# Last MLP run: second layer's operands exchanged, third layer in one VectorE operation

## The edit

The first MLP run stays as it is. In the last run:

- The second layer has the hidden activations as its stationary operand (96 samples wide) and the weights `top2[:, k, :]` as its moving operand (256 columns). The result has 96 samples on partitions and 256 hidden units on columns. There are four such matmuls, one for each quarter of the 512 hidden units of the first layer, where there were eight.
- The second layer's bias is put into the accumulator by a matmul of a row of ones with the row of biases, issued behind `mlp_first(1)`'s matmuls.
- ReLU and third layer are one VectorE operation, max(x, 0) times the third layer's weights, summed over the columns.
- Each quarter of the first layer signals on its own, both from TensorE to ScalarE and back.
- The last 96 scores are stored from 96 partitions, one element of each.
- Two more constants are loaded, one of them broadcast to 96 partitions, and there is one more memset.

```diff
+        last = MLP_ROWS[-1][1] - MLP_ROWS[-1][0]
+        ones = sb("ones", [1, last], f32)
+        bias_row = sb("bias_row", [1, N2], f32)
+        top3_row = sb("top3_row", [last, N2], f32)
+        weighted = sb("weighted", [last, N2], f32)
+        last_score = sb("last_score", [last, 1], f32)
+
...
         def mlp_bank(run, layer, m):
             if run:
-                return ps[:, (m, 4, 5)[layer], :]
+                return ps[:, (m, 4)[layer], :]
             return slot((f"mlp {layer}", run))[:, m // 2 if layer == 0 else 0, :]
+
+        def last_out():
+            return ps[0:last, 4, 0:N2]
...
-            for run, (lo, hi) in enumerate(MLP_ROWS):
-                sp.wait_ge(s_made, run + 1)
-                sp.dma_start(out_row[:, lo:hi], score[:, lo:hi]).then_inc(stored, 16)
+            lo, hi = MLP_ROWS[0]
+            sp.wait_ge(s_made, 1)
+            sp.dma_start(out_row[:, lo:hi], score[:, lo:hi]).then_inc(stored, 16)
+            lo, hi = MLP_ROWS[1]
+            sp.wait_ge(last_made, 1)
+            sp.dma_start(out[lo:hi, :], last_score[:, :]).then_inc(stored, 16)
             sp.wait_ge(stored, 16 * len(MLP_ROWS))
...
+                    pe.wait_ge(zeroed, 1)
+                    nc.tensor.matmul(last_out(), ones[:, :], bias_row[:, :], start=True, stop=False)
+
...
+            def last_run():
+                lo, hi = MLP_ROWS[1]
+                n = hi - lo
+                pe.wait_ge(feat1_last, 1)
+                for m in range(N1 // 128):
+                    nc.tensor.matmul(mlp_out_of(1, 0, m), top1a[:, m * 128:(m + 1) * 128],
+                                     feats[:, 0, lo:hi], start=False, stop=True).then_inc(h1_done, 1)
+                for k in range(N1 // 128):
+                    pe.wait_ge(h1_made, 2 + k)
+                    row = nc.tensor.matmul(last_out(), hid1[:, k, 0:n], top2[:, k, :], start=False,
+                                           stop=k == N1 // 128 - 1)
+                row.then_inc(row_made, 1)
...
             for m in range(n - LAG, n):
                 if m == n - 1:
                     mlp_first(1)
                 products(m)
-            for layer in range(3):
-                mlp_layer(1, layer)
+            last_run()
...
+            def last_hidden():
+                n = MLP_ROWS[1][1] - MLP_ROWS[1][0]
+                for m in range(N1 // 128):
+                    act.wait_ge(h1_done, 2 + m)
+                    nc.scalar.activation(hid1[:, m, 0:n], mlp_out_of(1, 0, m),
+                                         ACT.Relu, bias=biast1[:, m:m + 1]).then_inc(h1_made, 1)
...
-                              (biast2[:, :], bt2), (top3[:, :], wt3)):
+                              (biast2[:, :], bt2), (top3[:, :], wt3), (bias_row[:, :], bt2_row),
+                              (top3_row[:, :], wt3_row[0:1, :].to_broadcast([last, N2]))):
...
-            for layer in range(3):
-                mlp_out(1, layer)
+            last_hidden()
...
             nc.vector.memset(top1b[:, :], 0.0)
+            nc.vector.memset(ones[:, :], 1.0)
...
             last_sum(1)
+            dve.wait_ge(row_made, 1)
+            dve.wait_ge(mlp_in, 16 * MLPS)
+            nc.vector.scalar_tensor_tensor(weighted[:, :], last_out(), 0.0, top3_row[:, :], ALU.max, ALU.mult,
+                                           accum_out=last_score[:, :]).then_inc(last_made, 1)
```

More of the change, by code:

```diff
@@ L112, in psum_users, with dlrm_cin_program @@
     return users
-def dlrm_cin_program(nc, dense_t, ids, first_row, tables, w0_a, w0_b, b0, w1_all, b1, wt1, bt1, wt2, bt2, wt3,
-                     sel_bent, sel_slots, copies, out):
+def dlrm_cin_program(nc, dense_t, ids, first_row, tables, w0_a, w0_b, b0, w1_all, b1, wt1, bt1, wt2, bt2, wt3, bt2_row,
+                     wt3_row, sel_bent, sel_slots, copies, out):
     f32, bf16, i32 = mybir.dt.float32, mybir.dt.bfloat16, mybir.dt.int32
@@ L220, in dlrm_cin_program @@
         s_made = sem("s_made")
+        row_made = sem("row_made")
+        last_made = sem("last_made")
         stored = sem("stored")
@@ L224, in dlrm_cin_program @@
         block = ctx.enter_context(nc.Block())
-        CONSTS, BIASES, MLPS = 2, 2, 8
+        CONSTS, BIASES, MLPS = 2, 2, 10
         def rot(t, lo, hi):
@@ L343, in first_of, with mlp_layer @@
                 nc.tensor.matmul(to, top1b[:, ms], feats[:, 1, lo:hi], start=True, stop=False)
-            def mlp_layer(run, layer):
-                lo, hi = MLP_ROWS[run]
+            def mlp_layer(layer):
+                lo, hi = MLP_ROWS[0]
                 n = hi - lo
-                if not run:
-                    take_slot((f"mlp {layer}", run))
+                take_slot((f"mlp {layer}", 0))
                 if layer == 0:
-                    if run:
-                        pe.wait_ge(feat1_last, 1)
                     for m in range(N1 // 128):
-                        if not run:
-                            first_of(run, m)
-                        last = nc.tensor.matmul(mlp_out_of(run, 0, m), top1a[:, m * 128:(m + 1) * 128],
+                        first_of(0, m)
+                        last = nc.tensor.matmul(mlp_out_of(0, 0, m), top1a[:, m * 128:(m + 1) * 128],
                                                 feats[:, 0, lo:hi], start=False, stop=True)
@@ L359, in mlp_layer @@
                 if layer == 1:
-                    pe.wait_ge(h1_made, run + 1)
+                    pe.wait_ge(h1_made, 1)
                     for m in range(N2 // 128):
                         for k in range(N1 // 128):
-                            last = nc.tensor.matmul(mlp_out_of(run, 1, m), top2[:, k, m * 128:(m + 1) * 128],
+                            last = nc.tensor.matmul(mlp_out_of(0, 1, m), top2[:, k, m * 128:(m + 1) * 128],
                                                     hid1[:, k, 0:n], start=k == 0, stop=k == N1 // 128 - 1)
@@ L366, in mlp_layer @@
                 if layer == 2:
-                    pe.wait_ge(h2_made, run + 1)
+                    pe.wait_ge(h2_made, 1)
                     for k in range(N2 // 128):
-                        last = nc.tensor.matmul(mlp_out_of(run, 2, 0), top3[:, k:k + 1], hid2[:, k, 0:n],
+                        last = nc.tensor.matmul(mlp_out_of(0, 2, 0), top3[:, k:k + 1], hid2[:, k, 0:n],
                                                 start=k == 0, stop=k == N2 // 128 - 1)
                     last.then_inc(s_done, 1)
+            def last_run():
[10 more added lines that the diff above has]
+                row.then_inc(row_made, 1)
             pe.wait_ge(consts_in, 16 * CONSTS)
@@ L393, in _ @@
                             mlp_first(0)
-                        mlp_layer(0, MLP_AT.index(p))
+                        mlp_layer(MLP_AT.index(p))
             for m in range(n - LAG, n):
@@ L459, in dense_in, with mlp_out @@
                 nc.scalar.activation(feats[0:DENSE, 1, lo:hi], dense[:, lo:hi], ACT.Copy).then_inc(dense_made, 1)
-            def mlp_out(run, layer):
-                lo, hi = MLP_ROWS[run]
+            def mlp_out(layer):
+                lo, hi = MLP_ROWS[0]
                 n = hi - lo
                 if layer == 0:
-                    act.wait_ge(h1_done, run + 1)
+                    act.wait_ge(h1_done, 1)
                     for m in range(N1 // 128):
-                        last = nc.scalar.activation(hid1[:, m, 0:n], mlp_out_of(run, 0, m),
+                        last = nc.scalar.activation(hid1[:, m, 0:n], mlp_out_of(0, 0, m),
                                                     ACT.Relu, bias=biast1[:, m:m + 1])
@@ L470, in mlp_out @@
                 if layer == 1:
-                    act.wait_ge(h2_done, run + 1)
+                    act.wait_ge(h2_done, 1)
                     for m in range(N2 // 128):
-                        last = nc.scalar.activation(hid2[:, m, 0:n], mlp_out_of(run, 1, m),
+                        last = nc.scalar.activation(hid2[:, m, 0:n], mlp_out_of(0, 1, m),
                                                     ACT.Relu, bias=biast2[:, m:m + 1])
@@ L476, in mlp_out @@
                 if layer == 2:
-                    act.wait_ge(s_done, run + 1)
-                    nc.scalar.activation(score[:, lo:hi], mlp_out_of(run, 2, 0), ACT.Copy).then_inc(s_made, 1)
+                    act.wait_ge(s_done, 1)
+                    nc.scalar.activation(score[:, lo:hi], mlp_out_of(0, 2, 0), ACT.Copy).then_inc(s_made, 1)
+            def last_hidden():
[4 more added lines that the diff above has]
+                                         ACT.Relu, bias=biast1[:, m:m + 1]).then_inc(h1_made, 1)
             act.dma_start(first[:, :], first_row).then_inc(ids_loaded, 16)
@@ L519, in _ @@
                     dense_in(0)
-                    mlp_out(0, 0)
+                    mlp_out(0)
                 if t + 1 < NT:
@@ L526, in _ @@
                 if t == MLP_T:
-                    mlp_out(0, 1)
-                    mlp_out(0, 2)
+                    mlp_out(1)
+                    mlp_out(2)
```

(3 more changed lines are left out.)

## The program it belongs to

```python
e = jnp.stack([tbl_0[ids[:, 0]], ..., tbl_38[ids[:, 38]]], axis=1)   # (2048, 39, 16)

def _cin_layer(h, h0, W, b):
    z = jnp.einsum('bhd,bmd->bhmd', h, h0)
    z = z.reshape(z.shape[0], -1, z.shape[-1])
    y = jnp.einsum('oc,bcd->bod', W, z) + b[None, :, None]
    return jax.nn.relu(y)

y0 = _cin_layer(e, e, W0, b0)                    # 128 outputs
next_hidden, direct0 = y0[:, :64, :], y0[:, 64:, :]
direct1 = _cin_layer(next_hidden, e, W1, b1)     # 128 outputs
z = jnp.sum(jnp.concatenate([direct0, direct1], axis=1), axis=-1)   # (2048, 192)

h = jnp.concatenate([z, dense_ctx], axis=1)      # (2048, 208)
h = jnp.maximum(h @ W_top1 + b_top1, 0.0)        # 512 hidden
h = jnp.maximum(h @ W_top2 + b_top2, 0.0)        # 256 hidden
y = h @ W_top3                                   # (2048, 1)
```

## Where the time went without the edit

| what | value |
|---|---|
| time, three executions | 256.99, 276.01, 278.81 us (median 276.01) |
| profiled execution, its own time | 257.29 us |
| its span, slowest core (all cores) | 255.5 us (249.0 to 255.5) |
| mean granted TensorE clock, by core | 0.966 to 0.983 |
| TensorE matmul busy | 219.2 us, 86% of the span |
| VectorE busy | 155.6 us, 61% |
| ScalarE busy | 44.7 us, 17% |
| chain that ended last, by engine | PE 79%, issue 8%, DVE 5%, DMA 4%, ACT 3% |
| share of the chain, lines 363, 356, 343, 369 | 2%, 1%, 1%, 1% |

### Its profile

The page is one execution under the profiler, slowest core; times in us unless marked ns, Lnnn a source line. Parts: engine busy times, 40 slices in busy tenths (PEclk is TensorE's granted clock), DMA queues, the critical chain, the costliest instruction groups (busy, mean ns, idle before and its releaser), DMA issues.

```text
span 255.5 us, 1689 instructions; the slowest of 8 cores (249.0 to 255.5 us)
## 1 busy us (share of the span) xinstructions
PE 219.2 (86%) x561; PEld 97.9 (38%) x561; DVE 155.6 (61%) x151; ACT 44.7 (17%) x81; POOL 93.5 (37%) x84
## 2 busy tenths in 40 slices
PE   0007979999999980999999999999999999989956
PEld 0002434443444430344344434434443655334525
DVE  3105276569279906954996699867966864754010
ACT  2012041041114011111224110501301041010021
POOL 3877374447656874872887410000000000000000
PEclk9999999999999996599999999999999999999995
DMA  6913403898398959979946996987870000000000
GB/s 129 316 38 72 91 6 66 216 283 297 68 224 262 336 137 262 315 188 281 372 133 131 343 375 204 372 332 224 265 297 0 0 0 3 0 0 0 0 0 0
DMA packets 24471, 42.40 MB, mean 166 GB/s; under 512 B 3545, under 2 KB 5354, under 8 KB 24335
## 3 DMA queue, kind: packets, MB, share of 16 engines
q1 hardware_dynamic: 18676, 37.14, 44.9%
q10 hardware_dynamic: 3227, 4.50, 5.4%
q0 software_dynamic: 2560, 0.66, 4.6%
HBM read 39.49 MB, written 2.80 MB: 166 GB/s over the span
## 4 chain that ended last, share of the span: by engine, by line
PE 79%; issue 8%; DVE 5%; DMA 4%; ACT 3%; ACTq 0%; DVEq 0%
PE ps L325 69%; PE ps L312 4%; DMA sels<-sel_slots 3%; DVE z L560 3%; PE ps L363 2%; PE ps L356 1%; ACT relus L453 1%; DMA copies<-rots 1%; PE ps L304 1%; PE ps L343 1%; DVE feats L584 1%; PE ps L305 1%; PE ps L369 1%; DVE ep L578 1%; ACT hid L467 0%
## 5 line engine op out<-in xcount | busy, mean ns | idle before, releaser
L325 PE MATMUL ps<-z,w1s 128*128 128x512 f32 (+1 forms) x320 | 146.1, 602 | 3.3 <-ACT relus L453 1.8
L285 POOL DMA_INDIRECT rows<-tables,idx x80 | 93.3, 1167 | 54.1 <-DVE z L560 30.5
L560 DVE TENSOR_TENSOR z<-rots,y 128x1024 f32<-128x1024 f32 x70 | 83.7, 1219 | 18.6 <-PE ps L325 17.9
L325 PEld LDWEIGHTS ps<-z,w1s 128*128 128x128 f32 (+1 forms) x320 | 60.1, 191 | 77.6 <-issue 68.0
L325 PE MATMUL ps<-z,w0s 117*128 117x512 f32 x112 | 52.9, 613 | 0.0
L560 DVE TENSOR_TENSOR z<-rots 117x1024 f32<-117x1024 f32 (+1 forms) x20 | 21.3, 1085 | 21.0 <-issue 12.7
L325 PEld LDWEIGHTS ps<-z,w0s 117*128 117x128 f32 x112 | 21.8, 198 | 27.2 <-issue 24.8
L304 PE MATMUL ps<-ep,selb 128*128 128x512 bf16 x8 | 3.5, 432 | 27.6 <-issue 20.9
L560 DVE TENSOR_TENSOR z<-ps,rots 117x1024 f32<-117x1024 f32 (+1 forms) x12 | 12.8, 1089 | 11.5 <-issue 6.0
L560 DVE TENSOR_TENSOR z<-ps,y 128x1024 f32<-128x1024 f32 x10 | 12.2, 1219 | 11.1 <-PE ps L312 10.1
L444 ACT ACTIVATE y<-ps,bias 64x512 f32<-64x512 f32 x16 | 10.9, 680 | 44.4 <-PE ps L325 40.9
(11 more groups left out here) (27 smaller groups left out, 46.1 us busy)
## 6 DMA issues: line engine op xcount, KB each, us to landing
rots<-copies SPq DMA_DIRECT2D x42, 768.0 KB, 10.6
rots<-copies SPq DMA_DIRECT2D x7, 256.0 KB
copies<-rots ACTq DMA_DIRECT2D x7, 234.0 KB
w1s<-w_all SPq DMA_DIRECT2D x1, 1280.0 KB
rows<-tables,idx POOLq DMA_INDIRECT x80
copies<-rots ACTq DMA_DIRECT2D x7, 156.0 KB
sels<-sel_slots ACTq DMA_DIRECT2D x1, 640.0 KB
top<-wt ACTq DMA_DIRECT2D x1, 512.0 KB
```

What stands on the lines that cost most here:

```text
L285: pool.indirect_dma_start(rows[:, t, j * D:(j + 1) * D], None, tables, bass.IndirectOffsetOnAxis(ap=idx[:, at:at + 1], axis=0))\
L325: last = nc.tensor.matmul(accs[layer], weights, z[0:r, n % NZ, c, :], start=first_step and c == 0, stop=final and c == len(chunks(layer, i ...
L560: nc.vector.tensor_tensor(z[0:r, n % NZ, 0:w, :], operand, factor.unsqueeze(1).to_broadcast([r, w, COLS]), ALU.mult).then_inc(z_made, 1)
```

## Timing with the edit

The kernel now needs 8.5% more time.

The first comparison gave 278.8 to 280.5 us for the changed kernel in four executions (median 279.6) against 257.0 to 278.8 us for the kernel before in four (256.99, 258.36, 276.01 and 278.81). The ratio, from two executions of each, was 1.085 with an interval of 1.066 to 1.104. It sets the two short executions of the kernel before against two of the changed kernel in which four of eight cores had a lower TensorE clock. So two different things are in that number: that lower clock, which the kernel before shows too, and a slower end, which comes from the change.

The account below looks back on a forecast made before the run. The end is one chain, each step waiting for the one before: 7.75 us become 4.5, saving 3.2; bias pass 0.5, memset 0.1 and store 0.3 leave 2.3 net off 256.99, predicting 254.7 us, range 252.8 to 257.0.

Parts of the forecast that it names:

- The sum starts from 256.99 us: Whole kernel: net gain of 2.3 us taken off the 256.99 us of the kernel before.
- The second layer restructured saves 3.2 us up to the store: Last MLP run, first layer's matmuls to store issue: 7.75 us become 4.5, which is 3.2 us less.
- The wait for the hidden quarters: Between first and second layer: the 1.13 us wait goes, row passes beginning about 0.1 us after the first layer.
- The clock falls partway through the second layer, so its eight passes take 2.8 us: Second layer: first microsecond at clock 1.0, the rest at 0.5, together 2.8 us for eight passes of 256 columns.
- The 4 us between the last product and the fall of the clock: End of kernel: granted clock fell about 4 us after the last product and was assumed to do so again.
- The VectorE operation costs 0.5 us: After the second layer: operation over 256 columns, half of the 1.01 us for 512, 0.5 with its hand-over.
- The bias pass costs 0.5 us: TensorE before its last product: two records of 256 columns add 0.5 us.
- The memset costs 0.1 us: Ahead of the index addition: one more memset adds 0.1 us.
- The store from 96 partitions costs 0.3 us over the row: Last store: 96 elements from 96 partitions, estimated 0.3 us over the row's 1.5 from issue to span end.
- The prediction's case for a slower kernel: End: clock 0.5 for the whole second layer (0.9 more) and store landing 2.5 us later give 258 us; slower 0.04.

## Review

### Why the prediction was wrong

The measured 279.6 us has two causes. The forecast had 0.3 us for the one and no term for the other. The one that belongs to the change, and makes it slower at an equal clock, is its last store. It writes 96 scores as 96 pieces of 4 bytes into 384 adjacent bytes of DRAM, and from its issue to the end of the span 7.2 us pass where the row took 1.5. That is 5.7 us, at the very end of the chain, against the 2.7 us that the new second and third layers save. On a chip where all cores kept their clock the changed kernel took 261.3 us against 257.45 (ratio 1.0143), which also lies above the forecast range. With 384 bytes sent from one partition to the same place, and all work and waits before it kept, it took 255.6 us.

The larger cause, about 18 us (an estimate, 279.6 less 261.3, from two separate comparisons), is a lower TensorE clock on some cores. Four of eight cores in two executions of the first comparison, two of eight in the other two, had 0.88 on the mean, and in the profiled execution 0.81 from 30 to 188 us, which put their last ReLU 16 to 22 us behind that of the others. The unchanged kernel has it too: in a later execution it took 278.5 us with four cores at 0.87 to 0.88. Two of its four executions in the first comparison took 276.0 and 278.8 us; their clocks are not on record. What lowers the clock in some executions, and in none of 37 executions of this kernel and its variants on one chip, was not found, nor whether the change makes it more frequent. The cores of a pair (0 and 1, 2 and 3, and so on) went down together. The Trainium skill names a third clock level of 13/16 in "TensorE: Matmul & The Clock Gate", section "Seeing it yourself", from a limit on peak current, and says that it takes the whole die. The 0.81 agrees with the level. The profiled execution of the changed kernel, where two of the four cores of each die had it, does not agree with the whole die; in one later execution, with only the last store altered, all four cores of one die had it.

Point by point:

- *The sum starts from 256.99 us.* This was the fastest of three executions of the kernel before, and the other two, at 276.01 and 278.81 us, got no term and no chance. This step failed as well: in the first comparison every execution of the changed kernel was of the long kind.
- *The second layer restructured saves 3.2 us up to the store.* The mechanism was right, the size a little high: 2.7 us. The wait for the hidden quarters went under TensorE's work as forecast.
- *The clock falls partway through the second layer, so its eight passes take 2.8 us.* On the 24 profiled cores of three runs (the changed kernel twice, and once with its last store as a row) they took 2.7 to 3.6 us on twenty. On four the clock stayed full until they were over, and there they took 1.89 us, the 1.9 that the prediction had for a full clock. The 4 us between the last product and the fall of the clock were those of one core: on the eight cores of the kernel before it fell about 2 to 4 us after the last product, and on the twenty about 1.5 to 3.5 us after. On the slowest core of the changed kernel, run where all cores kept their clock, it fell about 2.7 us after, and the passes cost 3.3 us of the chain, 0.5 more than forecast.
- *The VectorE operation costs 0.5 us.* It took 0.42, and 0.48 passed from the end of the second layer to the issue of the store: right.
- *The bias pass costs 0.5 us.* Two records and a slower start of the products behind them cost 0.76: half as much again.
- *The memset costs 0.1 us.* With the two loads and the memset at the start added alone the time was 257.48 against 257.45: nothing.
- *The store from 96 partitions costs 0.3 us over the row.* This step failed. It measured 5.7, nineteen times as much. No run shows the 0.3: the prediction had no row of any store with such pieces and took a small correction to the time of another kind of store. Put into the kernel before by itself, the same kind of store cost even 10.3 us (267.7 against 257.45). The prediction's case for a slower kernel had the right suspect and 2.5 us for it, less than half of what came.

The net forecast was 2.3 us faster. With the store's term put right the same sum gives 3.1 us slower, and with every term as measured 3.7; on the chip where all cores kept their clock it was 3.8.

The Trainium skill, "DMA: Bandwidth & Descriptors", section "Specifications", says that transfers below 512 B are done as a read-modify-write. By that rule alone every one of the small stores would be slow. Here the row of 384 bytes took 1.5 us. With the store sent to a scratch tensor instead, on another chip, 96 single elements 2,048 bytes apart took 1.8, as fast as 96 pieces of 512 bytes (1.9). A read-modify-write of each piece could explain why adjacent pieces would wait for each other. But the spacing was never altered alone, without the tensor, and no run here shows what the memory does with them.

### What to carry to other kernels

Count the last store into any plan for the end of a kernel. A result with one element in each of many partitions, stored to adjacent addresses, can cost more than the compute that this layout saves (5.7 us against 2.7 here). A term for which the profile has no row deserves a measurement by itself, or a range wide enough to show that it is a guess. And before a time is laid on a change, compare the granted clock of every core in the stretch that the change leaves alone, and run both kernels on the same chip. A delay read on one core, such as the 4 us before the clock falls, is worth reading on all of them before it enters a sum.

### What the runs showed of the hardware

- The number of small pieces does not by itself set the time from issue to the end of the span: 112 packets took 6.5 to 7.4 us to adjacent addresses of the output and 1.7 to 1.8 us to addresses 2,048 bytes apart in a scratch tensor, on another chip; 2 packets with the same 384 bytes took 1.4 to 1.6 us to the output. The windows of core 7 of the changed kernel, run once more, show that the packets themselves pass in one microsecond (DMA share 0.06) and the rest is waiting:

```profile
252.00:253.00 1.00, 0.00 (x0) 0.00 (x0) 0.30 (x2) 0.00 (x0) 0.00 (x0) 1.00 0.00 0
253.00:254.00 1.00, 0.00 (x0) 0.00 (x0) 0.00 (x0) 0.00 (x0) 0.00 (x0) 1.00 0.06 0
254.00:255.00 1.00, 0.00 (x0) 0.00 (x0) 0.00 (x0) 0.00 (x0) 0.00 (x0) 0.98 0.00 0
255.00:259.50 4.50, 0.00 (x0) 0.00 (x0) 0.00 (x0) 0.00 (x0) 0.00 (x0) 0.50 0.00 0
```

- TensorE's granted clock had a level of 0.81 beside 1.0 and 0.5. In the profiled execution of the changed kernel it held on two pairs of cores, one in each die, from 8 us after the first matmul until about 190 us, and put their last ReLU 16 to 22 us later, more than any term of this change.
- The clock fell to 0.5 after the last product at different times on the cores: about 2 to 4 us after it in the kernel before, about 1.5 to 3.5 us in the changed kernel and in the one with the row store, and on four of those 24 cores only 7 us or more after it, behind the second layer.
- The same column store, put into the kernel before, took 11.7 and 10.2 us from issue to the end of the span on two cores and 6.8 to 7.5 on six. This was not explained.
